# A decoder layer on one core: self attention's sums with queries on partitions, and the cross query copied behind the self keys

## The edit

The two products of the self sums (values against weights, ones against weights) become one: the exponentials are the stationary operand, and the values, with a column of ones behind each head's 16, are the moving one of 34 columns. The sums then have queries on partitions, with 8 denominators a row. The reciprocal is taken of 128x8 numbers, the product is written to `o_s`, TensorE transposes `o_s`, and VectorE copies the transpose to `oT_s`, two small operations of the router later than the product stood. On ScalarE the copy of the cross query is moved behind the copies of the self query and of the four self key blocks.

```diff
-        v_s = sb("v_s", [P, P // WIN, KV, 32])
+        v_s = sb("v_s", [P, P // WIN, KV, 2 * (HD + 1)])
...
-        rden_s = sb("rden_s", [P, P]); ...
+        rden_s = sb("rden_s", [P, H]); o_s = sb("o_s", [P, P]); ...
...
@@ tensor
-                    for b in range(P // WIN):
-                        for g in range(4):
-                            pe.matmul(M0[32 * g:32 * g + 32, b * WIN:(b + 1) * WIN], v_s[:, b, g // 2, :], e_s[:, g, b * WIN:(b + 1) * WIN],
-                                      start=True, stop=True, tile_position=(0, 32 * g))
                     for g in range(4):
-                        mm = pe.matmul(M0[32 * g:32 * g + 32, P:2 * P], ones_s[:], e_s[:, g, :],
-                                       start=True, stop=True, tile_position=(0, 32 * g))
+                        for b in range(P // WIN):
+                            mm = pe.matmul(M0[32 * b:32 * b + 32, g * 2 * (HD + 1):(g + 1) * 2 * (HD + 1)], e_s[:, g, b * WIN:(b + 1) * WIN], v_s[:, b, g // 2, :],
+                                           start=True, stop=True, tile_position=(0, 32 * b))
                     mm.then_inc(S["s_pv"], 1)
                 if runs("cross", i):
                     cross_transposes(2)
...
                     pe.matmul(M1[:, 0:D], h_f[:, P:2 * P], w_sdown[:, 1, :], start=False, stop=True).then_inc(S["f_dn_ps"], 1)
+                if runs("self", i):
+                    wait(pe, "s_o", n_s)
+                    pe.transpose(M0[:, 2 * P:3 * P], o_s[:], ident[:]).then_inc(S["s_oT_ps"], 1)
                 if runs("cross", i):
                     cross_transposes(3)
@@ scalar
                 if runs("xproj", i):
                     wait(act, "x_qk_ps", n_xp)
                     wait(act, "s_qk_ps", n_sp)
-                    wait(act, "x_sc", n_x, 2)
-                    nc.scalar.activation(q_x[:], M2[:, 0:P], ACT.Identity, bias=bx_q).then_inc(S["x_q"], 1)
                     wait(act, "x_k", before("xproj", i))
                     nc.scalar.activation(kp_x[:], M2[:, P:P + SK], ACT.Identity, bias=bx_k).then_inc(S["x_kp"], 1)
...
                     k.then_inc(S["s_k"], 1)
+                if runs("xproj", i):
+                    wait(act, "x_sc", n_x, 2)
+                    nc.scalar.activation(q_x[:], M2[:, 0:P], ACT.Identity, bias=bx_q).then_inc(S["x_q"], 1)
@@ vector
+                heads = M0[:, 0:H * (HD + 1)].rearrange("p (h e) -> p h e", e=HD + 1)
                 if runs("self", i):
                     wait(dve, "s_pv", n_s)
-                    wait(dve, "s_oT", before("self", i))
-                    nc.vector.reciprocal(rden_s[:], M0[:, P:2 * P]).then_inc(S["s_rden"], 1)
+                    nc.vector.reciprocal(rden_s[:].rearrange("p (h a) -> p h a", a=1), heads[:, :, HD:]).then_inc(S["s_rden"], 1)
+                    wait(dve, "s_rden", n_s)
+                    wait(dve, "s_oT_ps", before("self", i))
+                    nc.vector.tensor_tensor(o_s[:].rearrange("p (h d) -> p h d", d=HD), heads[:, :, 0:HD], rden_s[:].rearrange("p (h a) -> p h a", a=1).to_broadcast([P, H, HD]), ALU.mult).then_inc(S["s_o"], 1)
                 if runs("ln3", i):
                     aggregate("ln3", i)
-                if runs("self", i):
-                    wait(dve, "s_rden", n_s)
-                    wait(dve, "s_out_ps", before("self", i))
-                    nc.vector.tensor_tensor(oT_s[:], M0[:, 0:P], rden_s[:], ALU.mult).then_inc(S["s_oT"], 1)
...
                     nc.vector.tensor_tensor(base[:], M3[:, E:2 * E], base[:], ALU.add).then_inc(S["f_base"], 1)
+                if runs("self", i):
+                    wait(dve, "s_oT_ps", n_s)
+                    wait(dve, "s_out_ps", before("self", i))
+                    nc.vector.tensor_copy(oT_s[:], M0[:, 2 * P:3 * P]).then_inc(S["s_oT"], 1)
```

More of the change, by code:

```diff
@@ L60 @@
 AHEAD = 4
-CONSTANTS = 16
+CONSTANTS = 15
 EARLY = 6
@@ L136, in decoder_program @@
         bk_half = sb("bk_half", [P, 4]); minus_sink = sb("minus_sink", [P, 1]); b_so = sb("b_so", [P, D]); b_xo = sb("b_xo", [P, D])
-        ones_s = sb("ones_s", [P, 32])
         stats = {n: sb(f"stats_{n}", [P, 6]) for n in ("ln1", "ln2", "ln3")}
@@ L148, in decoder_program @@
         xT_s = sb("xT_s", [P, WIN + P + 1]); q_s = sb("q_s", [P, P]); k_s = sb("k_s", [P, 4, WIN + P + 1])
-        v_s = sb("v_s", [P, P // WIN, KV, 32])
+        v_s = sb("v_s", [P, P // WIN, KV, 2 * (HD + 1)])
         rowmax = sb("rowmax", [P, H]); nmax_s = sb("nmax_s", [P, H]); z_s = sb("z_s", [P, H, 2 * WIN]); e_s = sb("e_s", [P, H // 2, P])
-        rden_s = sb("rden_s", [P, P]); oT_s = sb("oT_s", [P, P]); xb_s = sb("xb_s", [P, D])
+        rden_s = sb("rden_s", [P, H]); o_s = sb("o_s", [P, P]); oT_s = sb("oT_s", [P, P]); xb_s = sb("xb_s", [P, D])
         xcT = sb("xcT", [P, P + SK]); q_x = sb("q_x", [P, P]); k_x = sb("k_x", [P, 4, SK]); kp_x = sb("kp_x", [P, SK])
@@ L185, in decoder_program @@
             ln3_stats ln3_mv ln3_var ln3_shift ln3_rstd ln3_x ln3_dest ln3_sent
-            s_xT_ps s_xT s_qk_ps s_q s_k s_v_ps s_v s_sc s_rowmax s_max s_z s_z0 s_tr s_e s_pv s_rden s_oT s_out_ps s_xb s_done
+            s_xT_ps s_xT s_qk_ps s_q s_k s_v_ps s_v s_sc s_rowmax s_max s_z s_z0 s_tr s_e s_pv s_rden s_o s_oT_ps s_oT s_out_ps s_xb s_done
             x_T_ps x_T x_qk_ps x_q x_kp x_k x_v_ps x_v x_sc x_max x_z x_tr x_e x_pv x_t x_rden x_tn x_oT x_out_ps x_xb x_done xo_bT xo_ps xo_b
@@ L445, in step @@
                         wait_part(pe, "x_z", n_x, 2, 0)
-                    read(("s_k", n_s, 1), ("x_kp", b_xp, 1))
+                    read(("s_k", n_s, 1), ("x_q", b_xp, 1))
                     pe.transpose(M2[:, 0:P], xn["ln2"][:], ident[:])
@@ L451, in step @@
                     if isinstance(i, int):
-                        wait(pe, "x_kp", b_xp)
+                        wait(pe, "x_q", b_xp)
                         wait(pe, "s_k", b_sp)
@@ L621, in step @@
                     for hl in range(2):
-                        v = nc.scalar.copy(v_s[64 * hl:64 * hl + SINK, :, :, hl * HD:(hl + 1) * HD], M3[64 * hl:64 * hl + SINK, 0:P].rearrange("p (b h d) -> p b h d", h=KV, d=HD))
+                        v = nc.scalar.copy(v_s[64 * hl:64 * hl + SINK, :, :, hl * (HD + 1):hl * (HD + 1) + HD], M3[64 * hl:64 * hl + SINK, 0:P].rearrange("p (b h d) -> p b h d", h=KV, d=HD))
                     v.then_inc(S["s_v"], 1)
@@ L716, in _ @@
             nc.vector.memset(v_x[:], 0.0).then_inc(S["s_const"], 1)
-            nc.vector.memset(ones_s[:], 0.0).then_inc(S["s_const"], 1)
             nc.vector.memset(ends[:], 0.0).then_inc(S["s_const"], 1)
@@ L720, in _ @@
             nc.vector.memset(xT_s[:], 0.0).then_inc(S["s_const"], 1)
-            dve.wait_ge(S["s_const"], 7)
+            dve.wait_ge(S["s_const"], 6)
             for hl in range(2):
-                nc.vector.memset(ones_s[64 * hl:64 * hl + 64, hl * HD:(hl + 1) * HD], 1.0).then_inc(S["s_const"], 1)
+                nc.vector.memset(v_s[64 * hl:64 * hl + 64, :, :, hl * (HD + 1) + HD:(hl + 1) * (HD + 1)], 1.0).then_inc(S["s_const"], 1)
             for a in range(2):
@@ L730, in _ @@
                 rows = slice(64 * hl, 64 * hl + 64)
-                nc.vector.tensor_scalar(v_s[rows, :, :, hl * HD:(hl + 1) * HD], b_v[rows, :].rearrange("p (a h d) -> p a h d", a=1, h=KV).to_broadcast([64, P // WIN, KV, HD]),
+                nc.vector.tensor_scalar(v_s[rows, :, :, hl * (HD + 1):hl * (HD + 1) + HD], b_v[rows, :].rearrange("p (a h d) -> p a h d", a=1, h=KV).to_broadcast([64, P // WIN, KV, HD]),
                                         less_sink[rows, :], None, ALU.mult).then_inc(S["s_const"], 1)
```

## What the kernel has to compute

```python
def attn(x, sink_bias, Wq, bq, Wk, bk, Wv, bv, Wo, bo):   # H, KV, WIN, HD = 8, 2, 32, 16
    ...                                                    # q, k, v; the 2 k/v heads repeated to 8
    scores = jnp.einsum('bhqd,bhkd->bhqk', q, k) / jnp.sqrt(jnp.float32(HD))
    mask = (j <= i) & (j > i - WIN)
    scores = jnp.where(mask, scores, FP16_MIN)
    m = jnp.maximum(scores.max(axis=-1, keepdims=True), sink_bias)
    e = jnp.exp(scores - m)
    sink = jnp.exp(sink_bias - m)
    attn = e / (e.sum(axis=-1, keepdims=True) + sink)
    out = jnp.einsum('bhqk,bhkd->bhqd', attn, v)
    out = out.transpose(0, 2, 1, 3).reshape(b, s, H * HD)
    return out @ Wo.T + bo
...
x = x + attn(_layernorm(x), ...)
x = x + xattn(_layernorm(x), ctx, ctx, ...)
x = x + ffn(_layernorm(x), ...)
```

## Where the time went without the edit

| what | value |
|---|---|
| time, median of 3 runs | 1090.22 us (1090.17 to 1090.94) |
| the profiled execution: its time, its span | 1091.9 us, 1090.0 us |
| 300 to 500 us of the span: PE busy | 196.26 us of 200 |
| the same stretch: DVE, ACT, POOL busy | 183.17, 158.56, 124.56 us |
| the same stretch: granted TensorE clock | 1.00 |
| 830 to 1090 us (experts and gather): PE, DVE busy | 166.34, 130.57 us of 260 |
| reciprocal of the self sums, line 842 | 64 of 957 ns |
| step length in the loop (z_x, line 769, ran 66 times in 400 us, twice a step) | 12.12 us |

### Profiler output for the unedited kernel

One profiled execution on the slowest core, in us unless ns is written; L12 is line 12 of the kernel. 1 busy time (PEld: TensorE's weight loads), 2 busy tenths in 40 slices (PEclk: granted clock), 3 DMA queues, 4 the chain that ended last, 5 costly groups with the idle time before them and its releaser, 6 DMA issues. The chain is left out here.

```text
span 1090.0 us, 39621 instructions
## 1 busy us (share of the span) xinstructions
PE 947.9 (87%) x11753; PEld 694.1 (64%) x11754; DVE 848.4 (78%) x2368; ACT 701.1 (64%) x2203; POOL 628.6 (58%) x1238
## 2 busy tenths in 40 slices
PE   3799999999999999999999999999996589888800
PEld 2466777777776777677777777677664356656600
DVE  2479999999999999899999999999785345445448
ACT  3477777877877787877787787778662234444400
POOL 1236665666666665666566666666554277777730
PEclk9999999999999999999999999999997799999965
DMA  5000000000000000000000000000020333333359
GB/s 181 10 12 21 24 20 24 19 21 21 21 21 19 24 19 24 19 24 19 23 19 21 21 21 21 19 24 19 15 55 18 94 107 102 106 102 104 99 174 315
DMA packets 69218, 55.21 MB, mean 51 GB/s; under 512 B 10432, under 2 KB 63424, under 8 KB 69184
## 3 DMA queue, kind: packets, MB, share of 16 engines
q1 hardware_dynamic: 50944, 31.58, 10.1%
q0 software_dynamic: 8704, 17.91, 4.9%
q10 hardware_dynamic: 9536, 5.30, 1.6%
HBM read 32.66 MB, written 24.20 MB: 52 GB/s over the span
## 5 line engine op out<-in xcount | busy, mean ns | idle before, releaser
L1024 POOL DMA_INDIRECT made_rows<-rows_out,rows_in x144 | 137.8, 957 | 64.5 <-issue 38.0
L1010 POOL DMA_INDIRECT sent_rows<-rows_sent,row_i x128 | 130.8, 1022 | 61.5 <-issue 59.8
L769 DVE TENSOR_TENSOR z_x<-PS,max_x 128x960 f32<-128x960 f32 x128 | 147.3, 1151 | 7.6
L762 DVE TENSOR_REDUCE max_x<-PS 128x8 f32<-128x960 f32 x128 | 147.0, 1149 | 4.9 <-PE PS L363 4.7
L375 PE MATMUL PS<-pack_first,z_x 128*120 128x128 f32 x1024 | 147.1, 277 | 1.8 <-DVE z_x L769 1.8
L1001 POOL TENSOR_TENSOR k_x<-kp_x,pack_first 128x480 f32<-128x480 f32 x64 | 63.3, 989 | 145.9 <-ACT kp_x L659 145.9
L599 ACT ACTIVATE xn_ln<-X,shift_ln,rstd_ln 128x128 f32 (+1 forms) x192 | 91.3, 524 | 84.3 <-POOL shift_ln L976 84.3
L603 ACT ACTIVATE e_x<-PS 120x512 f32<-120x512 f32 x256 | 141.4, 615 | 5.7 <-PE PS L375 5.5
L363 PE MATMUL PS<-k_x,q_x 32*128 32x480 f32 x512 | 139.6, 621 | 0.2 <-issue 0.2
L375 PEld LDWEIGHTS PS<-pack_first,z_x 128*120 128x120 f32 x1024 | 115.5, 139 | 14.3 <-issue 12.3
L973 POOL TENSOR_TENSOR rstd_ln<-var_ln,minus_half 128x1 f32<-128x1 f32 x192 | 106.4, 554 | 29.9 <-POOL var_ln L970 28.9
(11 more groups left out here) (151 smaller groups left out, 2254.4 us busy)
## 6 DMA issues: line engine op xcount, KB each, us to landing
rows_in<-sent_rows SPq DMA_DIRECT2D x144, 64.5 KB
back<-made_rows SPq DMA_DIRECT2D x32, 256.0 KB, 5.4
X<-x SPq DMA_DIRECT2D x64, 64.0 KB, 1.8
out<-X ACTq DMA_DIRECT2D x32, 128.0 KB, 4.8
ctx_now<-ctx SPq DMA_DIRECT2D x64, 60.0 KB, 1.8
made_rows<-rows_out,rows_in POOLq DMA_INDIRECT x144, 2.3
w_up<-gate_up SPq DMA_DIRECT2D x1, 2048.0 KB, 7.9
sent_rows<-rows_sent,row_i POOLq DMA_INDIRECT x128, 2.4
```

The lines of the kernel that those rows point to most:

```text
L762: nc.vector.tensor_reduce(max_x[:, 8 * half:8 * half + 8], SC[1 - half][:, :, 0:4 * SK].rearrange("p b (h k) -> p b h k", k=SK), AX.X, ALU ...
L769: nc.vector.tensor_tensor(z_x[:, part, :].rearrange("p (b h) k -> p b h k", b=2), SC[1 - half][:, :, 0:4 * SK].rearrange("p b (h k) -> p b ...
L1010: nc.gpsimd.indirect_dma_start(sent[:, :], bass.IndirectOffsetOnAxis(row_i[:, s:s + 1], 0), rows_sent[:, s, :], None).then_inc(S["f_sent"] ...
L1024: nc.gpsimd.indirect_dma_start(made[:, :], bass.IndirectOffsetOnAxis(rows_in[:, u, a, D:W].bitcast(U32), 0), rows_out[:, u, a, :], None).t ...
```

## Forecast, written ahead of the run

The prediction took the 64 steps to be bound by one cycle of TensorE (98% busy) and VectorE (92%). Together 0.05 to 0.2 us less a step gave 3 to 12 us, taken as 7: 1083 us, range 1070 to 1094.

## Timing with the edit

Run time went down by 1.1%.

| | time, median of 4 runs | ratio to before, 95% interval |
|---|---|---|
| before, beside it | 1090.58 us (1090.17 to 1092.92) | |
| changed | 1078.81 us (1077.17 to 1079.96) | 0.9887 (0.9867 to 0.9906) |

The kernel is 11.8 us faster. The profiled execution has a span of 1076.8 us (before 1090.0). The last row maxima of the self scores start 13.4 us earlier (782.63 against 796.02 us) and what follows them takes as long as before (294.2 against 294.0 us), so all of the gain is in the 64 steps.

The account below looks back on a forecast made before the run.

Parts of the forecast that it names:

- Reciprocal to output projection stays as long: In each step, from reciprocal start to the projection's weight load: the new chain takes 1.34 us, as before.
- The residual sum comes about 0.2 us earlier: Behind the copy on VectorE: fewer operations, so residual sum and second norm's statistics end about 0.2 us earlier.
- counts in the steps where VectorE came last: The 0.2 us earlier residual sum and statistics shorten only steps where VectorE, not TensorE's self scores, came last.
- The earlier keys: Self keys ready 0.37 us earlier; at most 0.1 to 0.3 counts, by the band mask's load in the pass-ending step.
- VectorE works almost without a gap up to the reciprocal: In each step, VectorE is busy almost without a gap from the row maxima to the reciprocal.
- The danger named: Transpose, waiting on the product, stalls TensorE ahead of the last cross transposes; projection 0.1 us later a step, 1097 us; slower: 0.22.
- The part behind the steps: The experts' part, after the 64 steps, does not change.

## Review

### Why the prediction was right or wrong

The forecast was 1083 us (1070 to 1094), faster. Measured were 1078.81 us, ratio 0.9887 (0.9867 to 0.9906): direction and range hold, the gain is 11.8 us where 7 were taken, at the upper end of the 3 to 12 that the terms gave. It stayed inside them in part by luck: one term counted in twice as many steps as was said, and another counted for less.

**The main cause.** In the steady part of the 64 steps (a hardware loop, two steps a pass) each step is as long as VectorE needs from one set of self row maxima to the next, in its own order; TensorE's self scores, which the row maxima also need, are there earlier (0.20 to 0.42 us before and after the change). The self sums with queries on partitions shorten its tail: the reciprocal takes 0.19 in place of 0.96 us for one more copy of 0.29 us, and the self residual sum, behind which come only the second norm's statistics and the next row maxima, starts 10.88 and 10.87 us after the row maxima (steps that end a pass, and the others) in place of 11.07 and 11.12. With the sums alone the kernel took 1084.76 us (ratio 0.9938), 6.2 us less. That uncovered the self keys as the next limit, and taking the cross query's copy from ahead of them is the rest: moved alone it brought nothing (1090.64 us, ratio 0.9999), on top of the sums it makes 1078.81. Counted over 52 steady steps, 6.9 us are the sums' and 4.2 the move's; what the measured times show beyond that lies in the first steps and the last, which vary by more between kernels.

**Reciprocal to output projection stays as long: right.** 1.34 us was forecast for the new way over product, transpose and copy, like the old one; 1.28 was measured, most of the difference being the reciprocal (0.19 us where its bound of 0.25 was taken). With the transpose and its copy left out, so that the output is that of another product, the kernel took 1062.10 us: this trip gives away 16.7 us.

**The residual sum comes about 0.2 us earlier, as VectorE has fewer operations behind the copy: right in size**, 0.19 and 0.25. But by an estimate from the starts of VectorE's operations ahead of it, these alone would have let it start 0.36 us earlier. It now starts 0.15 us after the output projection's end in every kernel with the new sums, 0.27 and 0.33 us after it before: the way through TensorE has become what holds it, the one wait in VectorE's order that now costs time.

**The gain "counts in the steps where VectorE came last": this step failed.** By it VectorE came last in one step of two only. It rested on the profile's row that in every second step VectorE waits for TensorE's self scores, 11.6 us in 27 waits. The row is 11.6 us in 27 waits in the changed kernel too, and 11.6 or 11.7 us in all five experiments, and in the steps that end a loop pass the row maxima start 0.43 us behind VectorE's last instruction in all seven kernels, while the scores ended 0.29 to 0.46 us ahead of them. With the kernel before changed only so that the scores end 0.1 us later, those steps grew by 0.02. It was the turn of the loop on VectorE, and the gain counts in every step: 0.18 and 0.25 us where 0.11 was taken as the mean.

**The earlier keys, "at most 0.1 to 0.3" in the step that ends a pass: inside the bound, wrong in place and in kind.** They are ready 0.34 us earlier (0.37 was forecast) and are worth 0.16 us a pass: half of it in the other step, where with the sums alone the scores follow the keys and the row maxima start 0.11 us after the scores' end, and half in the step that ends the pass, where the cross scores behind them had been late. And they are no term of their own: nothing without the sums.

**VectorE works almost without a gap up to the reciprocal: true of its idle time (0.02 to 0.05 us ahead of the reciprocal), but TensorE held it there, and this was left out of the sum.** Before, the reciprocal started 0.04 us after the last ones' matmul ended, and 0.05 and 0.02 us behind the end of the statistics ahead of it on VectorE; where nothing holds it, as in the changed kernel, it starts 0.08 us before that end. So some 0.1 us were to be had from the 0.26 us by which TensorE's sums now end earlier. They were not: the reciprocal still starts at 8.97 us, now since VectorE comes late: the product that scales the cross attention's output takes 0.46 in place of 0.29 us, as GpSimd's copy of the rows to be sent now mostly starts ahead of it. With that copy made to wait for the product, the product took 0.29 us again and the reciprocal started at 8.79, but the kernel took 1076.87 us, not clearly less, and the steps were only 0.05 us shorter: the transpose stands behind the shared expert's products on TensorE.

**The danger named, the transpose stalling TensorE, did not come**: the projection starts 0.07 us earlier, not 0.1 later. The part behind the steps kept its length, as forecast (294.2 against 294.0 us).

### What to carry to other kernels

Before counting on a wait that the profile names, check its distance to both candidates in several steps: a distance that never changes belongs to the cause, here the engine's own turn of the loop. Two changes that free two chains are no sum: the second was worth nothing alone and 4 to 6 us behind the first, so a trial of each by itself would have thrown one away. And an operation made cheap by turning its layout has to pay for the way back: 0.77 us less of reciprocal left 0.2 us a step, and the trip back was worth more than the whole gain.

### What the runs showed of the hardware

A reciprocal of 128x128 from PSUM took 0.96 us, one of 128x8 0.19 us and one of 128x16 0.25 us, while a copy or product of 128x128 took 0.29: the reciprocal of that square cost three times what they did.

The turn from one loop pass to the next left 0.43 us of idle time on VectorE between the last instruction of a pass and the first of the next, in 26 passes of each of seven kernels (0.43 to 0.44 each time).

A VectorE product of two SBUF squares and a GpSimd copy of 128x256 in SBUF held each other up when they overlapped. The product took 0.29 us and the copy 0.40 us when nothing was in their way. In the changed kernel the copy's record starts between 0.17 us ahead of the product's and 0.02 us behind it in 46 of 56 steps (from 100 to 780 us), and the product took 0.37 to 0.56 us, the copy 0.40. In the kernel before the copy started 0.03 to 0.10 us behind the product in 50 of 55 steps, and there the product took 0.29 us and the copy 0.45 to 0.52. The Trainium skill, SBUF — State Buffer, section "Who interferes with whom", says that a VectorE instruction with two SBUF inputs contends with a GpSimd instruction that reads SBUF, and that the order of issue decides which of the two is blocked. The traces agree: before, the copy started 0.07 us behind the product (median) and was the one lengthened; after, it started up to 0.17 us ahead and the product was.
